# Feature stage of an attention block: query scores next to key scores, projection in two signals, transposes reordered, head sums and first normalisation on GpSimd

## The diff under test

The first normalisation and the sums of squares of each head move from VectorE to GpSimd, the sums as four halving additions, each but the last with a wait for the one before. TensorE multiplies the query scores right behind the key scores and transposes QK ahead of the second query half; the projection signals qk ahead of the V multiply. XSQ gets two buffers, and VectorE's low part of QKT comes behind the query subtraction.

```diff
@@ -164,7 +164,6 @@
         QKT = sb("QKT", [P, 2, 4, P], F32R, stack=s2)
         MXK, MXQ = sb("MXK", [P, NH], stack=s2), sb("MXQ", [P, NH], stack=s2)
         XSK = sb("XSK", [P, NH * NM], stack=s2)
-        XSQ = sb("XSQ", [P, NH * NM], stack=s2)
         PK = sb("PK", [P, 2, NH * NM], stack=s2)
         V1 = sb("V1", [P, 2, D], stack=s2)
         STAT1, MV1 = sb("STAT1", [P, 2, 6], stack=s2), sb("MV1", [P, 2, 2], stack=s2)
@@ -200,6 +199,7 @@
         R = sb("R", [P, TPC, 2, 4, 2])
         RB = sb("RB", [P, TPC, 2, P])
         MT = sb("MT", [P, 2, CH])
+        XSQ = sb("XSQ", [P, 2, NH * NM])
 
         PS = ctx.enter_context(nc.psum_tensor("PS", [P, 8, CH], F32))
 
@@ -214,8 +214,8 @@
 
         names = """w_in c_in vec_in pj_in id0 id_ok nb0 mh_ok mk0
                    wT wT_sb pT pT_sb sig sc_ok mod mod_sb setup_ok
-                   x_first x_rest ve1 rstd1 xh xT hT hT_hi hT_lo qkv qk_sb sq v_sb n2 qkT qkT_sb qkT_lo xwk xwq xk_sb xq_sb expk expq
-                   phik kv kv_sb eqt kvT phiq gated xb kw_ok
+                   x_first x_rest ve1 rstd1 xh xT hT hT_hi hT_lo qk qkv qk_sb sq v_sb n2 qkT qkT_sb qkT_lo xwk xwq xk_sb xq_sb expk expq
+                   phik kv n2_half kv_sb eqt kvT phiq gated xb kw_ok
                    den den_sb num num_sb denT rec rb rT mt yps x1
                    ve2 rstd2 ve3 rstd3 h2a h2m h2 x2 x2T xn_sb qp q_tmp q_hi q_lo scr0 scr1 scr2 vp v2_sb init_ok
                    q_in0 q_in1 q_in2 q_in3 q_in4 q_in5 kf0 kf1 kf2 kf3 k_in1 k_in2 k_in3 k_in4 k_in5 k_in6 k_in7
@@ -405,17 +405,38 @@
                 wait_apart(pool, (S["hT"], KD * (n + 1)), (S["hT_hi"], KD * (n + 1)))
                 g.tensor_tensor(HTR[:, 1], HT[:], HTR[:, 0].bitcast(F32), ALU.subtract).then_inc(S["hT_lo"], 1)
 
+            def first_norm(b, t, par, at):
+                n = b * NT + t
+                if at >= 2:
+                    wait_apart(pool, (S["xT"], n - 1))
+                if at == 0 and b > 0:
+                    wait_apart(pool, (S["pv"], SLOTS * b))
+                wait_apart(pool, (S["rstd1"], n + 1))
+                g.tensor_scalar(XH[:, par], X[:, t], MV1[:, par, 0:1], RSTD1[:, par:par + 1], ALU.subtract, ALU.mult
+                                ).then_inc(S["xh"], 1)
+
+            def norms(b, t, par):
+                wait_apart(pool, (S["sq"], b * NT + t + 1))
+                sq = SQ[:].rearrange("p (h d) -> p h d", d=DK)
+                for i, w in enumerate((8, 4, 2)):
+                    g.tensor_tensor(sq[:, :, 0:w], sq[:, :, 0:w], sq[:, :, w:2 * w], ALU.add).then_inc(S["n2_half"], 1)
+                    pool.wait_ge(S["n2_half"], 3 * (b * NT + t) + i + 1)
+                g.tensor_tensor(N2[:, par].rearrange("p (h o) -> p h o", o=1), sq[:, :, 0:1], sq[:, :, 1:2], ALU.add
+                                ).then_inc(S["n2"], 1)
+
             def prelude(b):
                 rsqrt_tile(b, 0, 0)
+                first_norm(b, 0, 0, 0)
+                rsqrt_tile(b, 1, 1)
+                first_norm(b, 1, 1, 1)
+                rsqrt_tile(b, 2, 0)
 
                 gate = MODB[:, bass.ds(b, 1), 0, :]
                 g.tensor_tensor(WoG[:], WoT[:], gate.broadcast_to([P, KD, D]), ALU.mult).then_inc(S["gated"], 1)
                 g.tensor_tensor(BOG[:], BO[:], gate.rearrange("p o d -> p (o d)"), ALU.mult).then_inc(S["gated"], 1)
 
-                rsqrt_tile(b, 1, 1)
-                rsqrt_tile(b, 2, 0)
-
                 low_h(b, 0)
+                norms(b, 0, 0)
                 low_h(b, 1)
 
             def batch(b):
@@ -427,10 +448,14 @@
                 def tile(t, par, at):
                     n = b * NT + t
 
+                    if at < NT - 2:
+                        first_norm(b, t + 2, par, at + 2)
                     if at >= 2:
                         wait_apart(pool, (S["kv"], n - 1))
                     wait_apart(pool, (S["expk"], n + 1))
                     g.tensor_scalar(PK[:, par], XSK[:], FAVOR_EPS, PHI, ALU.add, ALU.mult).then_inc(S["phik"], 1)
+                    if at < NT - 1:
+                        norms(b, t + 1, 1 - par)
                     if at < NT - 3:
                         rsqrt_tile(b, t + 3, 1 - par)
 
@@ -510,7 +535,7 @@
             def project(b, t, at):
 
                 n = b * NT + t
-                act.wait_ge(S["qkv"], n + 1)
+                act.wait_ge(S["qk"], n + 1)
                 if at >= 1:
                     act.wait_ge(S["qkT"], n)
                 a.activation(QK[:], bank(4), ACT.Copy).then_inc(S["qk_sb"], 1)
@@ -530,6 +555,7 @@
 
             def values_out(b, t, par, at):
                 n = b * NT + t
+                act.wait_ge(S["qkv"], n + 1)
                 if at >= 2:
                     act.wait_ge(S["kv"], n - 1)
                 a.activation(V1[:, par], bank(5)[:, 0:D], ACT.Copy).then_inc(S["v_sb"], 1)
@@ -561,14 +587,14 @@
                         squares(b, t + 1, at + 1)
                     if at < NT - 1:
                         values_out(b, t + 1, 1 - par, at + 1)
+                    if at < NT - 1:
+                        transposed(b, t + 1, at + 1)
                     if at >= 1:
                         query_features(b, t - 1, 1)
-                    if at < NT - 1:
-                        transposed(b, t + 1, at + 1)
                     if at < NT - 2:
                         modulated(b, t + 2, at + 2)
                     act.wait_ge(S["xq_sb"], n + 1)
-                    a.activation(XSQ[:], XSQ[:], ACT.Exp).then_inc(S["expq"], 1)
+                    a.activation(XSQ[:, par], XSQ[:, par], ACT.Exp).then_inc(S["expq"], 1)
 
                 over_tiles(tile)
                 query_features(b, NT - 1, 0)
@@ -733,6 +759,8 @@
             own(v.memset(DW[:], 0.0))
 
             def first_statistics(b, t, par):
+                if t >= 2:
+                    dve.wait_ge(S["xh"], b * NT + t - 1)
                 v.bn_stats(STAT1[:, par], X[:, bass.ds(t, 1)].rearrange("p t d -> p (t d)")
                            ).then_inc(S["dve_own"], 1)
                 own.n += 1
@@ -741,14 +769,6 @@
                 v.tensor_scalar(VE1[:, par:par + 1], MV1[:, par, 1:2], NORM_EPS, None, ALU.add
                                 ).then_inc(S["ve1"], 1)
 
-            def first_norm(b, t, par, at):
-                n = b * NT + t
-                wait_apart(dve, (S["rstd1"], n + 1))
-                if at >= 2:
-                    dve.wait_ge(S["xT"], n - 1)
-                v.tensor_scalar(XH[:, par], X[:, bass.ds(t, 1)].rearrange("p t d -> p (t d)"), MV1[:, par, 0:1],
-                                RSTD1[:, par:par + 1], ALU.subtract, ALU.mult).then_inc(S["xh"], 1)
-
             def low_qk(b, t):
 
                 n = b * NT + t
@@ -757,41 +777,31 @@
                                 QKT[:, 0].bitcast(F32).rearrange("p a n -> p (a n)"), ALU.subtract
                                 ).then_inc(S["qkT_lo"], 1)
 
-            def norms(b, t, par):
-                dve.wait_ge(S["sq"], b * NT + t + 1)
-                v.tensor_reduce(N2[:, par], SQ[:].rearrange("p (h d) -> p h d", d=DK), AX.X, ALU.add
-                                ).then_inc(S["n2"], 1)
-
-            def shifted(b, n, at, src, mx, dst, n2, ready, read_by, read_count, signal, between=None):
+            def shifted(b, n, at, src, mx, dst, n2, ready, read_by, read_count, signal):
 
                 dve.wait_ge(ready, n + 1)
                 sc = src.rearrange("p (h m) -> p h m", m=NM)
                 own(v.tensor_reduce(mx[:], sc, AX.X, ALU.max))
                 dve.wait_ge(S["n2"], n + 1)
                 own(v.scalar_tensor_tensor(mx[:], n2, 0.5, mx[:], ALU.mult, ALU.add))
-                if between is not None:
-                    between()
-                if at >= 1:
+                if read_count > 0 and at >= 1:
                     dve.wait_ge(read_by, read_count)
-                v.tensor_tensor(dst[:].rearrange("p (h m) -> p h m", m=NM), sc,
+                v.tensor_tensor(dst.rearrange("p (h m) -> p h m", m=NM), sc,
                                 mx[:].rearrange("p (h o) -> p h o", o=1).broadcast_to([P, NH, NM]),
                                 ALU.subtract).then_inc(signal, 1)
 
             def batch(b):
                 def tile(t, par, at):
                     n = b * NT + t
-                    shifted(b, n, at, bank(0, 2), MXK, XSK, N2[:, par, NH:], S["xwk"], S["phik"], n, S["xk_sb"])
-                    if at < NT - 2:
-                        first_norm(b, t + 2, par, at + 2)
+                    shifted(b, n, at, bank(0, 2), MXK, XSK[:], N2[:, par, NH:], S["xwk"], S["phik"], n, S["xk_sb"])
                     if at == 1:
                         dve.wait_ge(S["x_rest"], 16 * (NC - 1) * (b + 1))
                     if at < NT - 3:
                         first_statistics(b, t + 3, 1 - par)
 
-                    shifted(b, n, at, bank(2, 2), MXQ, XSQ, N2[:, par, :NH], S["xwq"], S["eqt"], 2 * n, S["xq_sb"],
```

(20 more changed lines are left out.)

## What the kernel has to compute

```python
def _layernorm(x, axis=-1, eps=1e-05):
    m = jnp.mean(x, axis=axis, keepdims=True)
    v = jnp.var(x, axis=axis, keepdims=True)
    return (x - m) / jnp.sqrt(v + eps)

    def _L0_attn_ref(x, Wq, Wk, Wv, Wo, bo, proj):
        def favorplus_features(x, proj):
            xw = jnp.einsum('bhtd,hmd->bhtm', x, proj)
            xw = xw - jnp.max(xw, axis=-1, keepdims=True)
            x_norm_sq = jnp.sum(x * x, axis=-1, keepdims=True)
            return jnp.exp(xw) * jnp.exp(-0.5 * x_norm_sq) + EPS
        ...
        Q = heads(Wq) / math.sqrt(dk)
        K = heads(Wk) / math.sqrt(dk)
        V = heads(Wv)
        phiQ = favorplus_features(Q, proj) * inv_sqrt_m
        phiK = favorplus_features(K, proj) * inv_sqrt_m
        KV = jnp.einsum('bhtm,bhtd->bhmd', phiK, V)
        Ksum = jnp.sum(phiK, axis=2)
        num = jnp.einsum('bhtm,bhmd->bhtd', phiQ, KV)
        den = jnp.einsum('bhtm,bhm->bht', phiQ, Ksum)[..., None] + EPS
        ...
    h = _layernorm(x, axis=-1) * (1 + ca) + sa
    x = x + ga * _L0_attn_ref(h, L0_attn_Wq, L0_attn_Wk, L0_attn_Wv, L0_attn_Wo, L0_attn_bo, L0_attn_proj)
    h = _layernorm(x, axis=-1) * (1 + cb) + sb
    x = x + gb * _L0_ffn_ref(h, ...)
```

## Where the time went without the edit

| what | value |
|---|---|
| median of 3 runs | 2090.26 us |
| profiled execution | 2096.37 us (span 2094.6 us) |
| TensorE matmul busy | 1808.6 us, 86% |
| VectorE busy | 1512.6 us, 72% |
| ScalarE busy | 1083.8 us, 52% |
| GpSimd busy | 993.1 us, 47% |
| one feature stage (576 to 726 us): TensorE, VectorE, ScalarE, GpSimd | 130.14, 117.92, 99.50, 46.34 us of 150 |

### Its profile

How to read it: one execution, slowest core, us unless ns; L and a number is a source line. 1 busy time by engine, 2 the same in 40 slices (tenths; PEclk the granted TensorE clock), 3 DMA queues, 4 the chain that set the end, 5 groups by cost and what they waited for, 6 DMA issues and landing times.

```text
span 2094.6 us, 30463 instructions
## 1 busy us (share of the span) xinstructions
PE 1808.6 (86%) x10752; PEld 1042.7 (50%) x10752; DVE 1512.6 (72%) x2733; ACT 1083.8 (52%) x1998; POOL 993.1 (47%) x654
## 2 busy tenths in 40 slices
PE   4788878999888876999988878699998887779997
PEld 3566443444366543444446654344436664434443
DVE  5688577777578677777758858777757885777774
ACT  0566232666567522466647743256665762326664
POOL 0332245666633235466753322666673322456665
PEclk8899888999999997999999999799999998879999
DMA  3000034001100004201020002500111000440011
GB/s 120 1 1 1 1 128 121 16 8 39 55 27 1 1 33 155 62 16 46 1 81 1 2 1 82 163 12 16 39 42 41 1 1 1 134 115 15 10 39 41
DMA packets 55711, 87.48 MB, mean 42 GB/s; under 512 B 13188, under 2 KB 32004, under 8 KB 52868
## 3 DMA queue, kind: packets, MB, share of 16 engines
q1 hardware_dynamic: 55560, 85.54, 14.2%
HBM read 49.68 MB, written 35.70 MB: 41 GB/s over the span
## 4 chain that ended last, share of the span: by engine, by line
PE 61%; DVE 21%; ACT 8%; issue 5%; DMA 2%; SPq 2%; POOL 1%; POOLq 0%; ACTq 0%; DVEq 0%
PE PS L1129 11%; PE PS L1254 11%; PE PS L1242 9%; PE PS L1267 5%; PE PS L1063 5%; PE PS L1031 4%; DVE MXP L817 4%; PE PS L1055 3%; DVE XSQ L776 3%; ACT XSQ L571 3%; PE PS L1035 3%; PE PS L1172 2%; PE PS L1199 2%; DVE QKT L756 2%; DVE QKS L867 2%
## 5 line engine op out<-in xcount | busy, mean ns | idle before, releaser
L817 DVE TENSOR_REDUCE MXP<-PS 128x1 f32<-128x512 f32 x960 | 598.3, 681 | 204.3 <-PE PS L1129 200.8
L476 POOL TENSOR_TENSOR TS<-PR 128x1024 f32<-128x1024 f32 (+1 forms) x256 | 573.4, 2240 | 337.3 <-ACT PR L642 333.7
L642 ACT ACTIVATE PR<-PS 128x512 f32<-128x512 f32 x960 | 504.9, 602 | 427.9 <-PE PS L1242 424.6
L1129 PE MATMUL PS<-KOP,QOP 96*128 96x512 f32 x960 | 423.4, 461 | 46.2 <-DMA KOP<-k_scr 35.5
L1242 PE MATMUL PS<-QOP,KOP 97*128 97x512 f32 x960 | 379.7, 409 | 18.6 <-ACT PR L642 12.6
L1129 PEld LDWEIGHTS PS<-KOP,QOP 96*128 96x128 f32 x960 | 191.1, 200 | 301.5 <-DVE MXP L817 175.7
L1254 PE MATMUL PS<-PR,V 128*32 128x512 f32 x1920 | 273.8, 606 | 0.0
L1063 PE MATMUL PS<-PB,QKT 128*128 128x512 f32 x768 | 221.4, 424 | 27.6 <-DVE QKT L756 27.6
L1242 PEld LDWEIGHTS PS<-QOP,KOP 97*128 97x128 f32 x960 | 181.6, 192 | 86.1 <-ACT PR L642 50.2
L433 POOL TENSOR_SCALAR PK<-XSK 128x1024 f32<-128x1024 f32 x64 | 67.2, 1051 | 283.4 <-DVE VE L741 212.3
L1063 PEld LDWEIGHTS PS<-PB,QKT 128*128 128x128 f32 x768 | 141.1, 191 | 71.0 <-DVE QKT L756 44.4
(11 more groups left out here) (143 smaller groups left out, 2583.3 us busy)
## 6 DMA issues: line engine op xcount, KB each, us to landing
KOP<-k_scr SPq DMA_DIRECT2D x84, 256.0 KB, 6.2
k_scr<-QKS SPq DMA_DIRECT2D x64, 256.0 KB, 2.8
QOP<-q_scr SPq DMA_DIRECT2D x180, 64.0 KB, 2.0
q_scr<-QKS SPq DMA_DIRECT2D x40, 256.0 KB, 2.9
X<-in_L_attn_x_dram SPq DMA_DIRECT2D x16, 512.0 KB, 4.7
out_dram<-X SPq DMA_DIRECT2D x16, 512.0 KB, 3.1
QOP<-MXT SPq DMA_DIRECT2D x240, 0.5 KB
KOP<-k_scr SPq DMA_DIRECT2D x48, 64.0 KB, 2.0
```

The lines of the kernel that those rows point to most:

```text
L476: g.tensor_tensor(sums(k)[:, 0:len(stage)], pair[:, :, 0], pair[:, :, 1], ALU.add).then_inc(S["psum_t"], 1)
L642: a.activation(PR[:, k % 2, w, q], bank(score_bank(p, n, w, q)), ACT.Exp).then_inc(S["ex"], 1)
L817: v.tensor_reduce(MXP[:, u % 2, i, kc:kc + 1], bank(max_bank(p)), AX.X, ALU.max).then_inc(S["am_rd"], 1)
L1129: mm(bank(max_bank(p)), QOP[0:96, u % QS6, i * P:(i + 1) * P], KOP[0:96, h % KS6, kc * CH:(kc + 1) * CH], start=True, stop=True).then_inc( ...
```

## A guess before measuring

A relay between engines, with no engine busy throughout, bounds the tile: 9.04 to 8.75 us saves 0.29 x 60, 17 us; filling gives back 3, so 2090.3 falls to about 2076 us, range 2060 to 2093.

## On the chip

New time over old: 0.9965, so close to no change.

The changed kernel takes 2084.22 us (median of 12 runs, 2080.63 to 2089.8) against 2091.53 for the kernel before (12 runs on the same chips): ratio 0.9965, 95% interval 0.9952 to 0.9978, or 7.3 us less. One of the 12 runs of the kernel before took 5873.09 us; without it that median is 2091.13. The time lies inside the range; the gain is half of the 14 us that were forecast.

What follows compares the result with a forecast made beforehand.

Steps and rivals of the forecast that it cites:

- the 14 us that were forecast: Whole kernel: 17 us saved on tiles less 3 us for filling, 14 to 15 us net, 2090.3 to about 2076.
- a relay through the key side: Tile before the change: 9.04 us, no engine busy throughout, running from key scores through Exp, copies and transposes to low_qk.
- The cycle of TensorE: Changed tile: SQ ends at 6.45 us, transposes and the rest take 2.25, giving 8.7 to 8.8, taken as 8.75.
- The filling of each batch's stage: Start of each batch's stage: GpSimd's serial work gives back about 0.7 x 4, or 3 us.
- GpSimd's added work: GpSimd, each tile: a normalisation and four halving additions, about 2.5 us in all, with over a microsecond of slack.
- VectorE's list: VectorE, each tile: loses head sums (0.68) and normalisation (0.40), ends low_qk at 8.6 us; next scores start at 8.65.
- The way to slower: TensorE: transposes and key_values end later, a tile every 9.3 us, 17 us more, 2107 us; chance of slower 0.12.

## Afterwards

### Why the gain was half of the forecast

**What made the kernel faster.** The new order, not the relief of VectorE. The prediction took the tile of the kernel before for a relay through the key side: key scores, key maximum and shift, Exp, the copies, the transposes, low_qk (VectorE's low part of QKT). That was misread. The chain of waits of the kernel before (start us, us, what) runs through the query side:

```profile
639.58 1.14 DVE XSQ L776
...
640.75 1.07 ACT XSQ L571
...
641.86 0.66 PE PS L1055 x4
642.52 1.39 PE PS L1031 x6
...
644.78 1.40 PE PS L1063 x6
646.18 0.45 PE PS L1055 x4
...
647.24 0.60 ACT QKT L529
...
647.94 0.69 DVE QKT L756
648.63 1.14 DVE XSQ L776
```

Query subtraction, Exp, query transposes, projection, query scores, second query half, QKT, low_qk: 9.04 us. The key side came through SQ to the transposes 0.35 us before TensorE was free for them (655.13 and 655.48). With query scores beside key scores the loop runs through the key side: key scores, maximum and shift, Exp, QK, SQ, and TensorE's rest, 8.83 us. With the new order, and both operations on VectorE, the kernel took 2078.84 us against 2091.19 before (ratio 0.9947, 0.9931 to 0.9964), with the changed kernel's tile of 8.83. With the two operations moved to GpSimd and all else as before it took 2096.61 (ratio 1.0022, 1.0009 to 1.0035), with a tile of 9.02.

**The cycle of TensorE, 8.7 to 8.8 us, taken as 8.75.** This is the step that failed, in size. The prediction let the chain through SQ end 6.45 us after the key scores start, and added 2.25 us for the transposes and what follows: 8.70, rounded up. SQ did end at 6.47 (648.84 less 642.37) and the rest took 2.22 (651.20 less 648.98). But the transposes started at 6.61: between SQ and a waiting TensorE lie 0.14 us. Before, TensorE came to these transposes without a wait, so no row there had that handoff; the chain above has 0.04 us from the query Exp to its transposes and 0.10 from ScalarE's QKT to VectorE. So the tile took 8.83 us, and the tiles saved 0.21 x 60 = 12.6 us and not 17.

**The filling of each batch's stage, 0.7 a batch or 3 us lost.** Too small as well. With the two operations moved and the order of before, the kernel took 5.4 us longer although its tile was 0.02 us shorter. GpSimd now does in a row what two engines did side by side: two normalisations of 1.22 us and the two gate multiplies stand ahead of its first low part of HT, which the first projection waits for. That low part ended 5.0 us after the first x transposes, the mean of four batches, against 3.1 before. From the first x transposes to the first key scores the four fillings took 54.7 us against 50.4. With only the gate multiplies moved behind the first low part it ended after 3.2 us, the fillings took 48.6 and the kernel 2079.31. The timed difference to the change, 5 us, lies at the edge of the intervals; that of the fillings agrees with it.

Both missed sizes point the same way: 12.6 less some 5 is 7.6, and 7.3 was measured. That closeness is partly luck, as the profiled pair differs by 13.3 us. Of these 12.2 lie in the feature stages: from the first to the last key maximum of a batch the four took 542.0 us before and 528.7 after, and from the first x transposes to the first key maximum 60.4 and 61.5. The latter differ by 1.1 and not by 4.3 because TensorE had a granted clock of 0.50 to 0.63 (all or most of it at the lower level, 1.2 GHz) at the first key scores in three of the four batches before, with 2.4 to 3.0 us up to the maximum, and of 1.00 (2.4 GHz) in all four after, with 1.7 us.

**GpSimd's added work, estimated at 2.5 us a tile, with enough slack.** It was 1.23 for the normalisation and 1.62 and 0.24 for the sums, 3.1 us. The slack was there: no GpSimd operation is in the loop of the steady tile. The table of engine selection in the Trainium skill's "GPSIMD Engine Reference", 4.1, says of GpSimd that "1-input is roughly line-rate". The trace disagrees for the normalisation, which has one tensor input and two scalars read per partition: 1.23 us on GpSimd, 0.40 on VectorE for 256 elements a partition. PK, whose scalars are constants, took GpSimd 1.04 us for 1024.

**VectorE's list (1.08 us less, low_qk done at 8.6).** The times were nearly right: low_qk ended at 8.61 (650.98 less 642.37). But it was the second chain, and the 1.08 us bought nothing here: with both operations put back on VectorE behind low_qk, it still waited 1.01 us for the scores; with the normalisation put back ahead of low_qk and the sums behind it the kernel took 2077.63 us.

**The way to slower, a tile of 9.3 us because the transposes end later.** The mechanism is the one that bounds the tile, and the early signal keeps it at a wait of 0.84 us. With the projection's one late signal the wait was 1.27, the tile 9.25 and the kernel 2110.17 us, slower than before. With TensorE's second query half moved into the wait the tile was 8.66 and the kernel 2075.78; there VectorE's chain is the loop.

**Open.** How much of each filling is TensorE's clock was not separated. Over the four fillings the granted clock was 0.50, 0.74, 0.87 and 0.87 before and 0.61, 0.87, 0.78 and 0.66 after; in the third filling of the changed kernel the last outputs' multiplies took 0.99 to 1.06 us a pair, and 0.59 a microsecond later. No run gave the kernel before only the early signal, or took the second buffer of XSQ or the new place of low_qk out of the change: of the parts of the order, the runs single out the early signal and the place of the second query half.

### What to carry to other kernels

Before work is taken off an engine, look whether the engine is in the loop that sets the tile, and not only how busy it is: here VectorE was busy 79% of the stage before and 1.08 us less a tile gained nothing, while the new order with its early signal gained 12 us. Read the loop from the chain of waits and not from the order of the computation. When the order changes, write down each place where an engine will wait that did not wait before and add the handoff there (0.14 us a tile is 8 us over the 60 tiles), and fill the new wait with work that is ready. Work put on a quiet engine is paid for where the stage fills, since there it stands in series ahead of the first product.

### What the runs showed of the hardware

- Small VectorE operations on SBUF data were stretched by a GpSimd operation beside them. The multiply NUM, 0.29 us alone, took 1.17 when it was issued 0.24 us into GpSimd's 1.26 us gate multiply, and ended 0.15 us behind it; MXQ took 0.34 us beside PK and 0.17 without it. The Trainium skill's "SBUF — State Buffer", "Who interferes with whom", says that a VectorE operation with two SBUF inputs contends with a GpSimd operation that reads SBUF, and that the shared port pair is an exclusive lock; these rows agree.
- The normalisation XH, 0.40 us on VectorE otherwise, took 1.24 in the kernel before when it was issued 0.18 us into the 1.27 us gate multiply (1069.21 and 1069.03). The subtraction XSQ, whose scores come from PSUM, took 1.22 us beside GpSimd's sums (649.16 and 649.18), as without them.
- The handoff from ScalarE to a waiting TensorE took 0.14 to 0.15 us at the transposes of QK in every kernel with the new order, against 0.04 us from the query Exp to the query transposes before.
